# Router logits of four tiles at once in column quarters of the array, with one transposition back

**Trace summary.** One profiled execution on the slowest core, in us unless ns is written; L12 is line 12 of the kernel. 1 busy time (PEld: TensorE's weight loads), 2 busy tenths in 40 slices (PEclk: granted clock), 3 DMA queues, 4 the chain that ended last, 5 costly groups with the idle time before them and its releaser, 6 DMA issues.

```text
span 354.0 us, 9093 instructions
## 1 busy us (share of the span) xinstructions
PE 327.8 (93%) x2566; PEld 299.3 (85%) x2566; DVE 255.2 (72%) x1004; ACT 194.5 (55%) x548; POOL 214.1 (60%) x235
## 2 busy tenths in 40 slices
PE   4889979999999999989879999999999999999970
PEld 3477868988888888978768899999999999999970
DVE  5988995998989899956555767666566634667761
ACT  2133544557565554757352667777776666666630
POOL 2012133577776767674555548887887776577686
PEclk9999989999999999999999999999999999999995
DMA  5949992122221111111157989999864114677211
GB/s 156 296 126 305 305 296 83 65 94 94 75 83 49 47 66 63 66 63 66 63 168 224 335 240 316 293 294 297 263 193 128 49 50 126 157 197 182 87 46 37
DMA packets 42290, 54.38 MB, mean 154 GB/s; under 512 B 5578, under 2 KB 29988, under 8 KB 42244
## 3 DMA queue, kind: packets, MB, share of 16 engines
q1 hardware_dynamic: 35460, 36.80, 36.9%
q0 software_dynamic: 6416, 16.88, 13.6%
q10 hardware_dynamic: 368, 0.13, 0.1%
HBM read 33.28 MB, written 20.50 MB: 152 GB/s over the span
## 4 chain that ended last, share of the span: by engine, by line
PE 81%; DVE 8%; ACT 3%; issue 3%; POOL 3%; DMA 1%; ACTq 0%; POOLq 0%; DVEq 0%
PE bank L667 20%; PE bank L691 19%; PE bank L578 8%; PE bank L565 6%; PE bank L495 4%; PE bank L496 4%; PE bank L579 3%; PE bank L510 3%; PE bank L511 3%; PE bank L535 3%; PE bank L522 2%; PE bank L486 2%; POOL out_dram L780 2%; PE bank L651 1%; PE bank L513 1%
## 5 line engine op out<-in xcount | busy, mean ns | idle before, releaser
L760 POOL DMA_INDIRECT slot_rows<-pay,sidx x64 | 68.0, 1062 | 31.8 <-issue 16.2
L892 ACT ACTIVATE hid<-bank,wb 128x128 f32<-128x128 f32 x256 | 73.0, 368 | 24.1 <-PE bank L667 20.2
L691 PE MATMUL bank<-w2all,hid 128*128 (+1 forms) x624 | 82.9, 276 | 0.0
L691 PEld LDWEIGHTS bank<-w2all,hid 128*128 128x128 f32 x624 | 75.9, 192 | 0.8 <-issue 0.7
L780 POOL DMA_INDIRECT out_dram<-pay x64 | 63.4, 990 | 18.3 <-issue 13.9
L667 PE MATMUL bank<-x1T,wb 128*128 128x128 f32 x512 | 67.7, 275 | 0.3 <-ACT x1T L879 0.3
L667 PEld LDWEIGHTS bank<-x1T,wb 128*128 128x128 f32 x512 | 62.2, 192 | 0.5 <-issue 0.5
L751 POOL TENSOR_TENSOR rstd<-ve,half 128x4 f32<-128x4 f32 x16 | 17.6, 1098 | 63.1 <-DVE nm L1009 63.1
L578 PE MATMUL bank<-s,hsb 128*128 128x128 f32 x256 | 41.1, 283 | 2.9 <-ACT hsb L843 2.3
L578 PEld LDWEIGHTS bank<-s,hsb 128*128 128x128 f32 x256 | 34.2, 191 | 6.4 <-ACT hsb L843 4.6
L834 ACT ACTIVATE pay<-pay,nbias,rstd 128x128 f32<-128x128 f32 x40 | 16.5, 482 | 36.1 <-POOL nbias L753 36.1
(11 more groups left out here) (202 smaller groups left out, 615.5 us busy)
## 6 DMA issues: line engine op xcount, KB each, us to landing
wb<-pair_weights SPq DMA_DIRECT2D x64, 258.0 KB, 3.7
pay<-slot_rows SPq DMA_DIRECT2D x37, 136.0 KB, 3.6
xg<-in_L_attn_u_dram SPq DMA_DIRECT2D x16, 256.0 KB, 4.0
pair_weights<-wall SPq DMA_DIRECT2D x2, 903.0 KB, 7.5
pair_weights<-wall SPq DMA_DIRECT2D x2, 774.0 KB, 11.8
pair_weights<-wall SPq DMA_DIRECT2D x2, 645.0 KB, 9.8
pair_weights<-wall SPq DMA_DIRECT2D x2, 516.0 KB, 8.1
wall<-in_L_ffn_rw_dram SPq DMA_DIRECT2D x8, 128.0 KB
```

Of the source, the lines that this page charges most:

```text
L691: last = mm(ps_y[v][:, k * P:(k + 1) * P], hid[v][:, k, b, :], w, start=b == 0, stop=b == HB - 1)
L760: pool.indirect_dma_start(rows_d, bass.IndirectOffsetOnAxis(ap=sidx[:, t:t + 1], axis=0), row(t).bitcast(I32), None).then_inc(scattered if ...
L892: last = act.activation(hid[v][:, k, b, :], ps_h[v][k][:, b * P:(b + 1) * P], ACT.Gelu, bias=w[:, HID + b:HID + b + 1])
```

**Timings so far.**

- median of three runs: 355.41 us
- the profiled execution: 355.79 us, span 354.0 us
- TensorE (PE) busy: 327.8 us, 93%
- VectorE (DVE) busy: 255.2 us, 72%
- ScalarE (ACT) busy: 194.5 us, 55%
- GpSimd (POOL) busy: 214.1 us, 60%

**Reference program.**

```python
x = _layernorm(x + _L0_attn_ref(x, ...), axis=-1)
x = _layernorm(x + _L0_ffn_ref(x, ...), axis=-1)

# inside _L0_ffn_ref, flat is [T, 128], router_w is [128, 8]
router_logits = flat @ router_w + router_b
router_probs = jax.nn.softmax(router_logits, axis=-1)
topk_probs, topk_idx = jax.lax.top_k(router_probs, TOP_K)
weights = jnp.zeros_like(router_probs).at[jnp.arange(T)[:, None], topk_idx].add(topk_probs)
sh = jax.nn.gelu(flat @ sw1 + sb1, approximate=False)
shared_out = (sh @ sw2 + sb2) / N_SHARED
...
```

**Patch.** Router weights, padded with zeros from 8 to 32 columns, become the weights, each tile's in one quarter of the array's columns, and the turned rows are streamed. The result, 4 x 32 logit rows by 128 tokens, is copied by ScalarE to SBUF and turned back by one transposition of TensorE. The new matmuls stand right behind to_state in the list of TensorE. The same diff moves four other things: the exponents of steps 17 and 19 on ScalarE, words(0) on TensorE, the wait of shared_first for value 21, and w9T from the bank of the logits to that of the turned rows.

```diff
--- before.py
+++ after.py
@@ -80,6 +80,7 @@
 LAG = 6
 FRONT = LAG
 DW, BATCH = 8, 4
+QUAD = 32
 SIZES = [BATCH] * (FULL // BATCH) + [FULL % BATCH] * (FULL % BATCH > 0)
 SIZES += [2] * (REST // 2 - 1) + [1] * (REST % 2 + 2)
 BATCHES = [(sum(SIZES[:m]), size) for m, size in enumerate(SIZES)]
@@ -195,9 +196,10 @@
 
         bank = [ctx.enter_context(nc.psum_tensor(f"bank{i}", [P, 512], F32)) for i in range(8)]
         ps_xT, ps_x1T, ps_b1, ps_b2, ps_r, ps_misc, ps_sh, ps_sy = bank
-        ps_lg = ps_misc[:, 0:PT * E]
-        ps_rank = ps_misc[:, PT * E:PT * E + (PT + 1) * NB]
-        ps_w9T = ps_misc[0:PT * M9, PT * E + (PT + 1) * NB:PT * E + (PT + 1) * NB + P]
+        ps_lg = ps_misc[:, 0:PT * QUAD]
+        ps_rank = ps_misc[:, PT * QUAD:PT * QUAD + (PT + 1) * NB]
+        ps_lgT = ps_x1T[:, P:2 * P]
+        ps_w9T = ps_x1T[0:PT * M9, 0:P]
         ps_t, ps_h, ps_y = bank[0:2], (bank[2:4], bank[4:6]), bank[6:8]
 
         cst = sb("cst", [P, where["from_turned"][1]])
@@ -217,6 +219,8 @@
         dcol = sb("dcol", [P, 1])
         dfree = sb("dfree", [P, P])
         rw = sb("rw", [P, E])
+        rwq = sb("rwq", [P, QUAD])
+        lgT = [sb(f"lgT{i}", [P, P]) for i in range(2)]
         rbias = sb("rbias", [P, E])
         g1T = sb("g1T", [P, P])
         g2T = sb("g2T", [P, P])
@@ -311,8 +315,8 @@
             sem(n) for n in ("xT_ps", "uT_sb", "b_ps", "z_sb", "run_sb", "rot_sb", "r_ps"))
         stats, aggr, mv_sb, pow_sb, rstd_sb, x1_sb, x1T_ps, x1T_sb, pre_sb, one_d = (
             sem(n) for n in ("stats", "aggr", "mv_sb", "pow_sb", "rstd_sb", "x1_sb", "x1T_ps", "x1T_sb", "pre_sb", "one_d"))
-        lg_ps, lg_sb, lgs_sb, ex_sb, route, bins_sb, w9_sb, w9T_ps, w9T_sb, meta_sb = (
-            sem(n) for n in ("lg_ps", "lg_sb", "lgs_sb", "ex_sb", "route", "bins_sb", "w9_sb", "w9T_ps", "w9T_sb", "meta_sb"))
+        lgT_ps, lgT_sb, lg_ps, lg_sb, lgs_sb, ex_sb, route, bins_sb, w9_sb, w9T_ps, w9T_sb, meta_sb = (
+            sem(n) for n in ("lgT_ps", "lgT_sb", "lg_ps", "lg_sb", "lgs_sb", "ex_sb", "route", "bins_sb", "w9_sb", "w9T_ps", "w9T_sb", "meta_sb"))
         rank_ps, rank_sb, hrank_sb, slots_sb, slot_sb = (
             sem(n) for n in ("rank_ps", "rank_sb", "hrank_sb", "slots_sb", "slot_sb"))
         sh_ps, sh_sb, sy_ps, xs_sb, scattered, scattered_last = (
@@ -517,24 +521,29 @@
                 pe.wait_ge(x1_sb, g + 1)
                 if g == 0:
                     pe.wait_ge(set_act, 4)
-                reused(pe, x1T_sb, g)
+                reused(pe, lgT_sb, g)
+                reused(pe, w9T_sb, (g + 2 - LAG) // 2 + 1)
                 for t in range(TPG):
                     last = pe.transpose(ps_x1T[:, t * P:(t + 1) * P], pay[:, g * TPG + t, X_AT:X_AT + P], ident)
                 last.then_inc(x1T_ps, 1)
 
-            def logits(g):
+            def turned_logits(g):
+
                 pe.wait_ge(x1T_sb, g + 1)
                 if g == 0:
-                    pe.wait_ge(set_act, 4)
+                    pe.wait_ge(set_pool, 4)
+                for t in range(TPG):
+                    last = mm(ps_lgT[t * QUAD:(t + 1) * QUAD, :], rwq[:, :], x1T[:, (g * TPG + t) * P:(g * TPG + t + 1) * P],
+                              start=True, stop=True, tile_position=(0, t * QUAD))
+                last.then_inc(lgT_ps, 1)
+
+            def logits(g):
+                pe.wait_ge(lgT_sb, g + 1)
                 if g % 2 == 0:
                     reused(pe, lg_sb, g // 2)
                 else:
-                    reused(pe, w9T_sb, g // 2)
-                for t in range(TPG):
-                    at = (g % 2 * TPG + t) * E
-                    last = mm(ps_lg[:, at:at + E], x1T[:, (g * TPG + t) * P:(g * TPG + t + 1) * P], rw[:, :],
-                              start=True, stop=True)
-                last.then_inc(lg_ps, 1)
+                    reused(pe, rank_sb, g // 2)
+                pe.transpose(ps_lg[:, g % 2 * P:(g % 2 + 1) * P], lgT[g % 2][:, :], ident).then_inc(lg_ps, 1)
 
             def ranks(j):
                 pe.wait_ge(bins_sb, j + 1)
@@ -547,7 +556,7 @@
 
             def turned_weights(j):
                 pe.wait_ge(w9_sb, j + 1)
-                pe.wait_ge(rank_sb, j + 1)
+                pe.wait_ge(lgT_sb, min(2 * j + LAG - 2, NG))
                 pe.transpose(ps_w9T, w9[:, :, :].rearrange("p t e -> p (t e)"), ident).then_inc(w9T_ps, 1)
 
             def shared_first(v):
@@ -555,7 +564,7 @@
                 if v == 0:
                     pe.wait_ge(w_in, BIG * 16)
                     pe.wait_ge(x1_sb, 4)
-                if v >= 2 * (NG - LAG) + 2:
+                if v >= 2 * (NG - LAG) + 1:
                     pe.wait_ge(sh_sb, v - 1)
                 else:
                     reused(pe, sh_sb, v)
@@ -609,33 +618,35 @@
                     to_state(i)
                 if i == 0:
                     output_maps()
+                if group(i, 3) is not None:
+                    turned_logits(i - 3)
                 if s is not None:
                     shared_first(2 * s)
                 if group(i, 1) is not None:
                     from_state(i - 1)
                 if group(i, -1) is not None:
                     inputs(i + 1)
+                if group(i, 3) is not None:
+                    logits(i - 3)
                 if s is not None:
                     if s % 2 == 0:
                         turned_weights(s // 2)
                     if table_of is not None:
                         counts(table_of)
                     shared_first(2 * s + 1)
+                    if s == 2 * FIRST + 1:
+                        words(0)
                     shared_second(2 * s)
                     if table_of == 1:
                         sums(1)
                     if s == NG - 1:
                         bin_bounds()
-                if group(i, 3) is not None:
-                    logits(i - 3)
                 if i % 2 and group(i, 5) is not None:
                     ranks((i - 5) // 2)
                 if s is not None:
                     shared_second(2 * s + 1)
                     if table_of is not None:
                         words(1) if table_of else sums(0)
-                    if s == 2 * FIRST:
-                        words(0)
                 if group(i, 2) is not None:
                     turned_rows(i - 2)
 
@@ -729,16 +740,19 @@
             pool.iota(pay[:, 0:NT, I_AT:I_AT + 1].bitcast(I32), pattern=[[P, NT], [1, 1]], base=0,
                       channel_multiplier=1).then_inc(set_pool, 1)
             pool.memset(pay[:, 0:NT, I_AT + 1:G_AT], 0.0)
+            pool.memset(rwq[:, :], 0.0)
             pool.memset(pay[:, 0:NT, G_AT + E:ROW], 0.0).then_inc(set_pool, 1)
+            pool.wait_ge(small_in, SMALL * 16)
+            pool.wait_ge(set_pool, 3)
+            pool.tensor_copy(rwq[:, 0:E], rw[:, :]).then_inc(set_pool, 1)
 
             def skipped(g):
 
                 pool.wait_ge(x_in[g % 4], g // 4 * 16 + 16)
                 if g == FRONT:
-                    pool.wait_ge(small_in, SMALL * 16)
-                    pool.wait_ge(set_pool, 3)
+                    pool.wait_ge(set_pool, 4)
                     pool.tensor_scalar(skip[:, :], dfree[:, :], 1.0, None, ALU.add).then_inc(set_pool, 1)
-                    pool.wait_ge(set_pool, 4)
+                    pool.wait_ge(set_pool, 5)
                 pool.tensor_tensor(pay[:, g * TPG:(g + 1) * TPG, S_AT:S_AT + P], xg[g % 4][:, :, :],
                                    skip[:, :].unsqueeze(1).to_broadcast([P, TPG, P]), ALU.mult).then_inc(skip_sb, 1)
 
@@ -824,6 +838,11 @@
                 reused(act, b_ps if g - 2 >= FRONT else r_ps, g - 1)
                 act.copy(uT[g % 2][:, :], ps_xT[:, :]).then_inc(uT_sb, 1)
 
+            def logit_columns(g):
+                act.wait_ge(lgT_ps, g + 1)
+                reused(act, lg_ps, g - 1)
+                act.copy(lgT[g % 2][:, :], ps_lgT).then_inc(lgT_sb, 1)
+
             def row_columns(g):
                 act.wait_ge(x1T_ps, g + 1)
                 act.copy(x1T[:, g * GT:(g + 1) * GT], ps_x1T[:, :]).then_inc(x1T_sb, 1)
@@ -855,9 +874,11 @@
 
             for i in STEPS:
                 s = group(i, LAG)
+                if group(i, 3) is not None:
+                    logit_columns(i - 3)
                 if s is not None:
                     shared_hidden(2 * s)
-                if i % 2 and group(i, 5) is not None:
+                if i % 2 and group(i, 5) is not None and i < NG:
                     exponents((i - 5) // 2)
                 if i == 0:
                     output_maps()
@@ -867,6 +888,8 @@
                     if s % 2 == 0:
                         weight_columns(s // 2)
                     shared_hidden(2 * s + 1)
+                if i % 2 and group(i, 5) is not None and i >= NG:
+                    exponents((i - 5) // 2)
                 if group(i, 1) is not None:
                     normalise(i - 1)
                 if group(i, 2) is not None:
@@ -1026,7 +1049,7 @@
 
                 lgs = lgx[:, :, 0:E]
```

(2 more changed lines are left out.)

**Estimate beforehand.** TensorE was taken to bound the kernel from 50 to 140 us. From 355.4 us, plus 4.5 for waits in four pairs of steps, minus 2 given back in the drain, it forecast 358.0 us, range 352.5 to 361.5.

**Outcome.** Slower: a run takes 5.8% more time than it did.

The changed kernel takes 376.26 us (median of 4 runs, 373.91 to 377.94) against 355.52 us before: ratio 1.0577, interval 1.0504 to 1.0649, so 5.0 to 6.5% slower. The forecast was 358.0 us with a range up to 361.5. The profiled execution took 377.79 us, its span is 376.0 us, the mean granted clock of TensorE 0.959 (0.984 before).

A forecast was written before the change was run, and what follows sets the result against it.

The forecast's parts named there:

- TensorE bounds the steps from 50 to 140 us: Full steps: TensorE is busy without a gap, VectorE close behind at 28.2 of 30 us; a step takes about 10.1 us.
- the wait for the copy makes two steps 21.4 us instead of 20.2: Full steps: the new matmuls wait for ScalarE's copy of the turned rows, so two steps take about 21.4 us, not 20.2.
- the one of 1.0 us in the next step: Full steps: after a 1.4 us wait of the new logits matmuls, a second wait of 1.0 us in the following step.
- the eight quarter passes take 0.3 to 0.55 us: Logits on TensorE: eight passes of 128 columns take 0.9 us in a row, 0.3 to 0.55 if the quarters overlap.
- some 3 us saved in all: Logits on TensorE: the new form saves 0.1 to 0.4 us a step, some 3 us in all, before any waits.
- the steps up to 150 us cost 4.5 us: Steps up to 150 us: four pairs, each about 21.4 us instead of 20.2, cost about 4.5 us.
- the drain, the last steps ahead of the expert stage, gives back about 2 us net: Drain: moved exponents, words and shared_first 21 outweigh the wait before from_state, giving back about 2 us net.
- some 4 us or more from the moves less 2 from the wait: Drain: gains from exponents' table loads (1.28 us each), words (2.2) and shared_first 21 (1.6), against some 2 us of wait.
- the strongest way to the other side: Whole kernel: VectorE and ScalarE slide earlier, swallow the wait, and it takes 351.5 us; any faster outcome was given 0.25.

**Why the prediction was right in direction and wrong in size.**

The main cause of the measured outcome is the place of the quarter matmuls, the four new ones that compute the logits, in TensorE's list. They stand ahead of from_state (the matmuls whose result VectorE and ScalarE normalise into the next rows) and wait for ScalarE's copy of the turned rows. With the same work, the copy of the logits and the transposition included, but the matmuls and that copy put where their operands are ready, the kernel took 351.94 us instead of 376.26; before the change it took 355.83. With the old form of the logits at the new, early place it took 387.73 us, and with the old form at the old place and three of the four other moves of the diff 353.54 us. So at either place the new form is the faster one, and the early place costs 24 us with the new form and 34 us with the old. Stretches below go by the starts of ScalarE's copies of the turned rows, one for each of the 16 groups.

- That TensorE bounds the steps from 50 to 140 us and the wait for the copy makes two steps 21.4 us instead of 20.2: right. Two steps of the changed kernel took 21.38 us (84.73 to 106.11), the path behind it was the one that was added up (to_state, VectorE, inverse root, normalisation, copy), and from the fifth to the fourteenth copy 5.0 us were lost where 4.5 were forecast (four pairs at 1.2 us would be 4.8). Of the two waits in a pair, 1.4 us was right (1.40 at 106.11); the one of 1.0 us in the next step did not come, for at 94.33 us the quarters follow to_state with no wait.
- That the eight quarter passes take 0.3 to 0.55 us, with some 3 us saved in all: the duration was right, 0.43 us behind the wait and 0.38 us among other matmuls, where eight passes one behind the other would be 0.89 us (two of from_state take 0.22). That is a factor of 2.3. The Trainium skill (TensorE: Matmul & The Clock Gate, Part 3, on packing small matmuls) gives 2.38 times for three column tiles with 512 columns streamed. These four tiles, with 128 columns and two passes each, come out near it. But the gain was small: well placed, the new form was worth 1.6 us of the whole kernel. The trace of that kernel shows what took over: its chain lies on VectorE from 100.60 to 118.2 us and then on GpSimd and ScalarE up to 126.9, where with the old form it stayed on TensorE from 101 to 122 us without a break.
- That the steps up to 150 us cost 4.5 us, as four pairs of full steps, and nothing else on the way: this is the step that failed. The forecast asked when the operand is ready only for full steps, those from 50 us on in which the shared expert is worked too, and put the filling, the first steps, at nothing without a reason. There the same order closes a loop: quarter matmuls, from_state, moments, inverse root, normalisation, copy, quarter matmuls. It took 9.97 us a step, where the first copies had come 5.8 and 6.4 us apart. From the first to the fifth copy it took 41.2 us instead of 29.4: +11.8 us, over half of the loss. With only the four matmuls moved behind from_state that stretch took 31.1 us, and the kernel 365.23 us.
- That the drain, the last steps ahead of the expert stage, gives back about 2 us net, some 4 us or more from the moves less 2 from the wait: wrong in sign, and both terms were off. The moves of exponents, words and the bank wait alone took the kernel from 355.83 to 353.54 us, 2.3 us. But the stretch from the fourteenth copy to the expert stage got 5.5 us longer, 46.0 us. With the same work and the late place it took 38.4 us, so the early place costs 7.6 us there, not 2. At 170.42 the quarters come behind a wait of 3.59 us; then shared_first (the shared expert's first layer) takes 1.71 us and at 181.91 2.01 us, against 0.86, with a granted clock of 0.56 from 170.8 to 174.7 us and of 0.50 from 182.0 to 184.8.
- The clock was not in the forecast at all. Behind a wait of 3.12 us from_state ran at a granted clock of 0.50, and took 4.5 us instead of 2.7. With matmuls of no use put into the wait, in four steps of the filling only, the clock stayed at 1.00 behind it (39.70 to 43.30 us) and the kernel was faster, 371.15 us. So some 5 us of the loss come from the clock in the filling. In the drain only the rows speak for it; no run filled the waits there, and what the clock costs there stays open.
- That, as the strongest way to the other side, the engines slide earlier and swallow the wait, for 351.5 us: that did not happen by itself. The 351.94 us came only when the order was changed, and that it is nearly the same number is chance: 2.3 us come from the moves and 1.6 from the form, where the forecast had some 4 and some 3.

**What to carry to other kernels.**

Before an operation is moved up in the list of an in-order engine, look up when its operand is ready in every phase of the pipeline, filling and drain too, and ask what stands behind it in the list: if that leads back to the operand, a loop is closed, and its whole latency becomes the step. A new producer and its copy have to be placed in the lists of both engines, for with the copy of the logits left first in ScalarE's list, and only the matmuls moved, full steps took 22.2 us a pair, more than with the wait on TensorE (21.4). A wait on TensorE is priced with what the clock does behind it.

**What the runs showed of the hardware.**

A wait of 3.12 us on TensorE was followed by 3.4 us at a granted clock of 0.50, one of 1.96 us by 3.7 us at 0.54, while waits of 1.40 to 1.58 us in full steps left it at 1.00. The length of the one wait does not tell it, though: in the kernel with the old form at the early place, waits of 1.07 and 1.06 us in full steps (up to 87.94 and 111.50) were followed by 4 us at 0.64 and 0.69, and in the drain of the changed kernel a wait of 0.68 us (up to 191.16) by 4 us at 0.57.

The executions of the changed kernel differed by 4 us, and went with the clock: 373.91 us at a mean of 0.971, 377.94 us at 0.959.

In the old form, in the kernel before, the logits' weight load of 128 columns took 192 ns; that of 32 columns, in the kernel with the new form late, takes 107. The load of 128 columns for the transposition back took 141 ns in the changed kernel, so the columns are not all of it.

```profile
L535 PEld LDWEIGHTS bank<-rw,x1T x104: 190/192/192, 56.9 to 171.8; 128*128 128x128 f32 x104
```

```profile
L537 PEld LDWEIGHTS bank<-x1T,rwq x128: 106/107/110, 30.7 to 168.3; 128*32 128x32 f32 x128
L537 PE MATMUL bank<-x1T,rwq x128: 270/273/298, 30.7 to 168.4; 128*32 128x128 f32 x128
```
